# Weight slabs replaced two in each step of a fused recurrent-attention layer

## The edit

The key slab moves from the third step to the fourth, and one gate slab (5) from the fifth to the sixth, so that every step replaces two slabs. ScalarE's wait for the key projection moves with the key slab. The sync engine's loads follow the same table.

```diff
-REPLACED = {2: [0, 1, KEYS], 3: [2], 4: [3, 4, 5], 5: [VALUES], 6: [6, 7]}
+REPLACED = {2: [0, 1], 3: [KEYS, 2], 4: [3, 4], 5: [5, VALUES], 6: [6, 7]}
...
                         if s < 5:
                             act.wait_ge(pe_g, after(T + CU + s - 2))
-                        if s == 2:
+                        if s == 3:
                             act.wait_ge(pe_kp, after(U + 1))
                         if s == 5:
                             act.wait_ge(pe_vp, after(U + 1))
```

## The computation

```python
xn = layernorm(x)
q, k, v = rope(xn @ Wq.T), rope(xn @ Wk.T), xn @ Wv.T    # 32, 8 and 8 heads
dt = softplus(xn @ Win.T + dt_bias); G = cumsum(-exp(A_log_bias) * dt)  # in a chunk
y_intra = (q k^T * causal decay(G)) @ (v * dt)           # inside a chunk of 128
state   = state * exp(G_last) + k_dec^T @ (v * dt)       # from chunk to chunk
y = y_intra + (q * exp(G)) @ state
y = y / rms(y) * gnorm_w * silu(xn @ Wg.T)
s = y.reshape(B, L, 4096) @ Wo.T
g = silu(xn @ kernel + bias + lora(xn))
out = x + s * g
```

## The kernel as it stood

| | before |
|---|---|
| time, median of 3 runs | 1920.49 us (1918.37 to 1924.57) |
| the profiled execution | 1919.52 us, span 1917.7 us |
| PE (matmul) busy | 1821.9 us, 95% |
| DVE (VectorE) busy | 1500.7 us, 78% |
| ACT (ScalarE) busy | 1228.8 us, 64% |
| POOL (GpSimd) busy | 1092.3 us, 57% |
| DVE `wl<-raw,wh` 128x512 | x222, 245.7 us, mean 1146 ns |

### One profiled run, no edit

The page is one execution under the profiler, slowest core; times in us unless marked ns, Lnnn a source line. Parts: engine busy times, 40 slices in busy tenths (PEclk is TensorE's granted clock), DMA queues, the critical chain, the costliest instruction groups (busy, mean ns, idle before and its releaser), DMA issues. The chain is left out here.

```text
span 1917.7 us, 29192 instructions
## 1 busy us (share of the span) xinstructions
PE 1821.9 (95%) x8264; PEld 1447.4 (75%) x8264; DVE 1500.7 (78%) x2729; ACT 1228.8 (64%) x2396; POOL 1092.3 (57%) x858
## 2 busy tenths in 40 slices
PE   5999999999999999999999999999999999999996
PEld 4767777777778787777877777777777777777874
DVE  5566878788887878888788888878787888878784
ACT  4655666666666666666656666666666666666663
POOL 3345566565655565656556565655555555655564
PEclk9999999999999999999999999999999999999998
DMA  6322111111212111121343212121121202121112
GB/s 226 121 83 72 50 56 54 52 58 35 71 44 66 49 44 60 39 70 38 127 143 94 71 38 73 39 60 55 49 65 39 66 27 82 33 66 49 55 61 83
DMA packets 69597, 127.70 MB, mean 67 GB/s; under 512 B 7504, under 2 KB 8096, under 8 KB 69536
## 3 DMA queue, kind: packets, MB, share of 16 engines
q1 hardware_dynamic: 68880, 125.33, 20.3%
q0 software_dynamic: 656, 1.64, 0.3%
HBM read 114.10 MB, written 12.85 MB: 66 GB/s over the span
## 5 line engine op out<-in xcount | busy, mean ns | idle before, releaser
L1424 POOL TENSOR_TENSOR yw<-yw,s 128x512 f32<-128x512 f32 x128 | 164.4, 1285 | 444.2 <-ACT yw L780 444.0
L482 PE MATMUL pO<-wh,yq 128*128 128x512 f32 (+1 forms) x1032 | 348.1, 398 | 5.6 <-POOL yq L1429 5.6
L1071 DVE SCALAR_TENSOR_TENSOR pS<-pS,scal,dec 128x128 f32<-128x128 f32 x512 | 145.0, 353 | 167.9 <-PE pS L482 124.0
L1429 POOL TENSOR_TENSOR yq<-yw,yq 128x512 fp32r<-128x512 f32 x128 | 209.3, 1635 | 94.7 <-ACT yq L780 89.5
L482 PE MATMUL pQ<-xh,wh 128*128 128x512 f32 x512 | 250.1, 488 | 0.0
L1060 DVE TENSOR_TENSOR wl<-raw,wh 128x512 fp32r<-128x512 f32 x222 | 245.7, 1146 | 0.0
L482 PEld LDWEIGHTS pO<-wh,yq 128*128 128x128 f32 (+1 forms) x1032 | 195.1, 189 | 52.0 <-issue 6.0
L1410 POOL TENSOR_TENSOR q<-tq,tr 128x512 f32<-128x512 f32 x128 | 165.5, 1293 | 90.9 <-DVE tr L1105 67.3
L482 PE MATMUL pG<-xh,wh 128*128 128x512 f32 x512 | 212.2, 415 | 0.0
L780 ACT ACTIVATE sg<-gcb 128x512 f32<-128x512 f32 x136 | 85.7, 630 | 186.8 <-DVE gcb L1142 184.0
L1420 POOL TENSOR_TENSOR qe<-q,eg 128x512 f32<-128x512 f32 x128 | 198.6, 1552 | 7.9 <-POOL q L1410 5.4
(11 more groups left out here) (200 smaller groups left out, 4420.1 us busy)
## 6 DMA issues: line engine op xcount, KB each, us to landing
raw<-wstream SPq DMA_DIRECT2D x224, 256.0 KB, 2.8
gb<-decay_rows SPq DMA_DIRECT2D x128, 256.0 KB, 3.2
acc<-x SPq DMA_DIRECT2D x16, 256.0 KB, 8.0
fg<-gate_layer SPq DMA_DIRECT2D x16, 256.0 KB, 2.9
fx<-x SPq DMA_DIRECT2D x16, 256.0 KB, 3.5
out<-fg SPq DMA_DIRECT2D x16, 256.0 KB, 2.1
x_hi<-xh SPq DMA_DIRECT2D x2, 1024.0 KB, 4.9
x_lo<-xl SPq DMA_DIRECT2D x2, 1024.0 KB, 7.4
```

The lines of the kernel that those rows point to most:

```text
L482: return nc.tensor.matmul(o, l, r, start=start, stop=stop)
L1071: last = stt(out=pS[:, c], in0=pS[:, c], scalar=scal_v[:, DT, s, h:h + 1], in1=dec[:, c], op0=ALU.mult, op1=ALU.mult)
L1424: tt(heads(yw[:, :]), heads(yw[:, :]), chunk_of(s_v, s), ALU.mult).then_inc(g_t, 1)
L1429: tt(yl[:, :], yw[:, :], yh[:, :].bitcast(F32), ALU.subtract).then_inc(g_yl, 1)
```

## Forecast, written ahead of the run

The prediction took TensorE to bound the kernel, busy 95% of the span. Gains of 0.6 and 0.6 us less a 0.3 us wait gave 0.9 us a group run, times 16 about 14 us: 1907 us, range 1896 to 1918 us.

## Measured

Run time went up by 0.91%.

The changed kernel took 1938.97 us (median of 5 runs, 1937.96 to 1943.87) against 1922.19 us for the kernel before in the same measurement (5 runs). The ratio is 1.0091, with a 95% interval of 1.0075 to 1.0107: slower by 0.9%, where 0.7% faster was forecast. The profiled execution took 1940.97 us, its span is 1939.2 us, 21.5 us longer than before, and the granted clock is 0.992 in both. So the clock has no part in it.

What follows compares the result with a forecast made beforehand.

Steps and rivals of the forecast that it cites:

- TensorE bounds the kernel, and its two waits a group run stand in the steps of three slabs: TensorE busy 95% of the span; its waits for sq, 39.2 us in total, stand in the third and fifth steps.
- The third step gains 0.6 us: Third step: with two low parts ahead instead of three, sq comes 0.6 us earlier, leaving about 0.7 us of wait.
- The fifth step's low parts come 1.1 us earlier: Fifth step: low parts take 2.45 us instead of 3.59, so sq comes 1.1 us earlier, more than its 0.90 us wait.
- The second slab of the fourth step costs up to 1.28 us, and half of the fifth step's gain is given back: Fourth step: added slab ahead of the gate clamp delays the gated product into the fifth step, leaving a 0.6 us gain.
- The sixth step pushes the seventh by 0.6 to 1.2 us and makes a wait of about 0.3 us: Sixth step: added slab delays the seventh's sq, some 0.5 us early before, by 0.6 to 1.2 us; new wait about 0.3 us.
- The sum: Per group run: 0.6 + 0.6 - 0.3 = 0.9 us gained, times 16 about 14 us, all reaching the end.
- The unfavourable way named in the prediction: Both added slabs cost 1.28 us, late rms delays decl in the fifth step, seventh waits 0.8 us: about 1925 us.

## Looking back

### Why the prediction was wrong

**The main cause.** A slab's low part is one subtract on VectorE. The change moved two of these subtracts in each group run (the 8 steps over one group's weights) from a place where one more takes 0.61 us to a place where it takes 1.70 us. A subtract reads both inputs from SBUF. When it started while GpSimd was in an instruction that reads SBUF, it ended only some 0.6 us after that instruction: at 1324.3 us after GpSimd's sum `q` (the query) had ended at 1323.7, and at 1326.0 after its product `qe` (the query times the decay) had ended at 1325.4. In the steps of three slabs the third subtract came after `qe`, with GpSimd idle; as second subtract of the fourth and sixth steps it runs beside `qe`.

The bill is 2 x (1.70 - 0.61) = 2.2 us a group run, in the 15 of 16 group runs that replace slabs 33 us, and VectorE's subtracts indeed took 280.1 us instead of 245.7 us. With `qe` held in the fourth and sixth steps until the second subtract was done, and nothing else changed, the 222 subtracts took 246.9 us and the kernel took 1908.21 us, against 1938.97 us without the wait and 1922.55 us before the change. So the contention in these two steps turned a gain of 0.8% into a loss of 0.9%.

The Trainium skill (SBUF — State Buffer, section "Who interferes with whom") states that a VectorE instruction with two inputs in SBUF contends with a GpSimd instruction that reads SBUF, and that this matters whenever two of them overlap in time; the ends above agree. The forecast did not lay GpSimd's instructions beside VectorE's. The trace of the kernel before had the price already: of the three subtracts in its third step one took 1.78 us and the others 0.68 and 0.70 us.

**TensorE bounds the kernel, and its two waits a group run stand in the steps of three slabs**: right. There TensorE waited for `sq`, the low part of the squares that VectorE computes behind the subtracts, 1.34 us in the third step and 0.90 us in the fifth, and the time of a group run followed TensorE's waits in every kernel that ran.

**The third step gains 0.6 us**: right. The wait fell from 1.34 to 0.72 us; three subtracts took 3.01 us and two take 2.40 us.

**The fifth step's low parts come 1.1 us earlier**: mis-sized. It was 0.61 us (3.59 to 2.98). The 2.45 us for a pair was taken from the seventh step. There, as in the third, the low part of the keys comes first on VectorE, and the pair starts 1.15 us after `q` has started, so its first subtract is hardly held up by it. In the fourth, fifth and sixth steps the pair starts 0.56 us after `q` has, and is held up by both `q` and `qe`: 1.28 + 1.70 us.

**The second slab of the fourth step costs up to 1.28 us, and half of the fifth step's gain is given back**: the path was right, the term was mis-sized, and with it the sign of the fifth step's term was wrong. This is the term that failed most. The slab cost 1.70 us, so the gate clamp, the sigmoid, the rms scale and the gated product of the fifth step came late: VectorE stood idle 1.30 us for the gated product there, TensorE waited 0.59 us for the low part of the scores, and its wait for the low part of the squares stayed at 0.93 us. Instead of a gain of 0.6 us the fifth step became 0.85 us longer (15.79 to 16.64 us between scores matmuls). With the key slab alone moved to the fourth step the kernel took 1933.56 us, ratio 1.0062.

**The sixth step pushes the seventh by 0.6 to 1.2 us and makes a wait of about 0.3 us**: the path was right, the size wrong. The added slab took 1.70 us on VectorE, of which 1.53 us reached the seventh step's `sq`; the wait was 0.85 us, and the step grew from 15.09 to 16.20 us. That `sq` had been 0.5 us early, as the prediction had it: TensorE's matmul started 1.31 us after it, and starts 0.82 us after it where it waits. With one gate slab alone moved to the sixth step the kernel took 1929.72 us, ratio 1.0034.

**The sum.** Forecast was -0.9 us a group run (-0.6 in the third step, -0.6 in the fifth, +0.3 in the seventh). Measured were -0.64 us in the third step, +0.85 in the fifth and +1.11 in the seventh, in sum +1.3 us, or 1.35 us from one group run to the next (109.03 to 110.38 us). Times 15 (the prediction took 16, but the last group run replaces none of these slabs) that is 20 us, against 21.5 us more span in the profiled runs and 17 us between the medians. The unfavourable way named in the prediction, with full cost of both slabs and a late `decl`, was this one, but priced with 1.28 us a slab and so at 1925 us; it should have been priced with the time of a subtract beside `qe`. With `qe` held, a group run took 108.13 us, 0.90 us less than before, and the kernel took 1908.21 us, close to the forecast of 1907 us. That the sums agree is in part luck: the terms there were -0.63 us in the third step, -0.31 in the fifth and +0.04 in the seventh.

### What to carry to other kernels

An instruction's price belongs to its place. Before moving a VectorE instruction with two SBUF inputs, lay GpSimd's timeline beside the old place and the new one, and take the mean of a group (1146 ns here, of 0.68, 1.28 and 1.78 us) for no place at all. Where GpSimd has slack behind it, one semaphore wait that holds its instruction until VectorE's is done can be worth more than the move: here it cost GpSimd 1.23 us of idle time in a step, and it was still idle for 4.11 us before its next instruction in the fourth step, and saved 1.1 us of the pair in each of the two steps. And work spread evenly over steps is not spread evenly over time: a burst behind a shared resource's busy stretch can be the cheaper place.

### What the runs showed of the hardware

- A 128x512 float32 subtract of two SBUF tensors on VectorE took 0.68 us beside an idle GpSimd, 1.28 us when GpSimd's `q` (a sum of two SBUF tensors) had begun 0.56 us before it and 1.78 us when `qe` (a product of two) had begun 0.3 us before it. GpSimd paid as well: `qe` took 1.30 us alone and 1.53 to 1.75 us where a subtract had begun before it. VectorE's `sq`, with one input in PSUM, kept 0.68 us beside `qe`.
- A new wait of TensorE cost more than the trace writes beside it. The seventh step got a wait of 0.85 us and became 1.11 us longer; in the fifth the waits rose by 0.62 us and the step by 0.85 us. Where a wait only changed its length (third step, 1.34 to 0.72 us), the step changed by as much, 0.64 us. So each wait that is new adds about 0.25 us to its idle time. Of this 0.16 us is overlap that is lost: matmuls start 0.23 us apart and last 0.39 us each, and the idle time is counted from the end of the last one. In the seventh step the two matmuls behind the new wait also took 0.70 us where they took 0.62 us without it. This is why the gate slab's move cost 0.51 us a group run, where its waits alone (-0.60 and +0.86 us) come to 0.26 us.
